# FFN tail of a fused attention kernel: the integer tiles turned by transposing transfers

### What is the reference?

```python
x = x + cross_attention(layernorm(x), ctx, mask)        # x: [8, 256, 256] f32, 16 heads
def act_quant(x):
    scale = 127.0 / clip(max(abs(x), axis=-1), EPS)
    return clip(round(x * scale), -128, 127) / scale
def bitlinear(x, w):                                    # w rounded to -1, 0, 1 times a scale
    return act_quant(x) @ weight_quant(w).T
g = bitlinear(layernorm(x), w_gate)                     # E = 256 -> I = 1024
u = bitlinear(layernorm(x), w_up)
h = square(relu(g)) * u
return x + bitlinear(h, w_down)                         # 1024 -> 256
```

### Which lines change?

The integers of x and of h are turned by `dma_start_transpose`, SBUF tile to SBUF tile, issued by SyncE; the TensorE transposes (`turn_x`, `turn_h`) and the copies out of PSUM (`xq_out`, `h_turned`) are gone. VectorE's `result` works on the tile three back, after the whole of `h_scale`, where it worked on the tile two back between the parts of `h_scale`. SyncE's loop of stores becomes a straight list in which each store stands ahead of the transposing transfers of that turn.

```diff
+            def load_x_turned(t):
+                s = t.mod(2)
+                sp.wait_ge(xq_ready, t.val(1, 1))
+                if t.i is not None or t.c >= 2:
+                    sp.wait_ge(gate_done, t.val(1, -1))
+                    sp.wait_ge(up_done, t.val(1, -1))
+                sp.dma_start_transpose(xq_tr[:, s, :, :], xq[:, t.mod(XQ_SLOTS), :]).then_inc(xq_tr_loaded[s], 16)
+
+            def load_h_turned(t):
+                s = t.mod(2)
+                sp.wait_ge(hq_ready, t.val(1, 1))
+                if t.i is not None or t.c >= 2:
+                    sp.wait_ge(down_done, t.val(1, -1))
+                sp.dma_start_transpose(hq_tr[:, s, :, :], hq[:, s, :]).then_inc(hq_tr_loaded[s], 16)
...
-            with sp.Fori(0, TILES // 2) as i:
-                for c in range(2):
-                    store(At(c, i, 2))
+            load_x_turned(At(0))
+            load_x_turned(At(1))
+            for t in range(TILES):
+                if t >= 3:
+                    store(At(t - 3))
+                if t + 2 < TILES:
+                    load_x_turned(At(t + 2))
+                load_h_turned(At(t))
+            for t in range(TILES - 3, TILES):
+                store(At(t))
...
 TensorE: inner(t, gate) and down(t) wait on the transfers; turn_x, turn_h removed
-                    pe.wait_ge(xq_tr_ready, t.val(1, 1))
+                    pe.wait_ge(xq_tr_loaded[t.mod(2)], t.div(2, 16, 16))
...
-                pe.wait_ge(hq_tr_ready, t.val(1, 1))
+                pe.wait_ge(hq_tr_loaded[t.mod(2)], t.div(2, 16, 16))
...
 ScalarE: xq_out removed from body
 VectorE:
-            def h_scale(t, res=True):
+            def h_scale(t):
...
-                if res:
-                    result(t + -2)
...
-            def body(t, res=True, lag=True):
+            def body(t, res=True):
                 hidden(t)
-                h_scale(t, res)
-                if lag:
-                    h_turned(t + -1)
+                h_scale(t)
+                if res:
+                    result(t + -3)
```

More of the change, by code:

```diff
@@ L59 @@
 XQ_SLOTS = 4
-X_BANK, H_BANK = 5, 4
 TURN_STEPS = (7, 8, 9, 10, 12, 13)
@@ L265, in build @@
         x_affine_ready, xq_ready, factor_ready = sem("x_affine_ready"), sem("xq_ready"), sem("factor_ready")
-        xq_turned, xq_tr_ready = sem("xq_turned"), sem("xq_tr_ready")
+        xq_tr_loaded = [sem(f"xq_tr_loaded{n}") for n in range(2)]
+        hq_tr_loaded = [sem(f"hq_tr_loaded{n}") for n in range(2)]
         gate_done, up_done = sem("gate_done"), sem("up_done")
         relu_read, relu2_ready, hid_ready, h_scale_ready = sem("relu_read"), sem("relu2_ready"), sem("hid_ready"), sem("h_scale_ready")
-        h_rounded, hq_ready, hq_turned, hq_tr_ready = sem("h_rounded"), sem("hq_ready"), sem("hq_turned"), sem("hq_tr_ready")
+        h_rounded, hq_ready = sem("h_rounded"), sem("hq_ready")
         down_done, y_ready = sem("down_done"), sem("y_ready")
@@ L535, in x_integers @@
                 if t >= XQ_SLOTS:
-                    pool.wait_ge(xq_turned, t + 1 - XQ_SLOTS)
+                    pool.wait_ge(xq_tr_loaded[t % 2], 16 * ((t - XQ_SLOTS) // 2 + 1))
                 pool.tensor_scalar(xq[:, t % XQ_SLOTS, :], xr, -ROUND, 1.0, ALU.add, ALU.mult).then_inc(xq_ready, 1)
@@ L541, in h_integers @@
                 if t >= 2:
-                    pool.wait_ge(hq_turned, t - 1)
+                    pool.wait_ge(hq_tr_loaded[t % 2], 16 * (t // 2))
                 pool.tensor_scalar(hq[:, t % 2, :], h_round[:, t % 2, :], -ROUND, 1.0, ALU.add, ALU.mult).then_inc(hq_ready, 1)
@@ L684, in step @@
                         max_out(At(s + 1))
-                    if u == 3 and s == STEPS_B - 1:
-                        xq_out(At(0))
                     if u == 4 and s % 2 == 0 and s in TURN_STEPS:
@@ L692, in step @@
                     attn_out(At(s // 2 - 1))
[L694 to L698, removed]
             def rectify(t):
@@ L718, in scale_h, with body @@
                                scale=hs[:, 2, bass.ds(t.val(), 1)]).then_inc(h_rounded, 1)
-            def body(t, more=True):
+            def body(t):
                 rectify(t)
                 square(t)
-                if more:
-                    xq_out(t + 1)
                 scale_h(t + -1)
@@ L740, in _ @@
             square(At(0))
-            xq_out(At(1))
             attn_out(At(B - 1))
@@ L751, in _ @@
             body(At(TILES - 2))
-            body(At(TILES - 1), False)
+            body(At(TILES - 1))
             scale_h(At(TILES - 1))
@@ L923, in step @@
                         turn_max(s + 1)
-                    if u == 2 and n + 1 == STEPS_B:
-                        turn_x(At(0))
                     if u == 2 and not odd and n in TURN_STEPS:
@@ L983, in body @@
                 inner(t, 1, hid_ready, up_done)
[L984 to L987, removed]
                 if more > 0:
@@ L1014, in _ @@
             turn_o(At(STEPS_B - 1))
-            turn_x(At(1))
             inner(At(1), 0, relu_read, gate_done)
@@ L1019, in _ @@
             project_out(At(B - 1))
-            turn_x(At(2))
             inner(At(2), 0, relu_read, gate_done)
@@ L1028, in _ @@
             for t in (TILES - 2, TILES - 1):
-                turn_h(At(t))
                 down(At(t))
@@ L1279, in h_scale @@
                 dve.reciprocal(hs[:, 2, at], hs[:, 1, at]).then_inc(h_scale_ready, 1)
[L1281 to L1285, removed]
             def result(t, i=None):
@@ L1294, in result @@
                                          ALU.mult, ALU.add).then_inc(y_ready, 1)
-            def body(t, res=True, lag=True):
+            def body(t, res=True):
                 hidden(t)
-                h_scale(t, res)
-                if lag:
-                    h_turned(t + -1)
-            body(At(0), res=False, lag=False)
+                h_scale(t)
+                if res:
+                    result(t + -3)
+            body(At(0), res=False)
             residual(At(B - 1))
@@ L1309, in _ @@
             furthest(At(B - 1))
-            body(At(2))
+            body(At(2), res=False)
             scales(slice(EARLY, TILES), 2)
@@ L1320, in _ @@
                 body(At(t))
-            result(At(TILES - 2))
-            h_turned(At(TILES - 1))
-            result(At(TILES - 1))
+            for t in range(TILES - 3, TILES):
+                result(At(t))
 NAMES = ["x", "ctx_1024", "mask_BxS2_ik0", "L0_xattn_Wq", "L0_xattn_bq", "L0_xattn_Wk", "L0_xattn_bk", "L0_xattn_Wv",
```

### What does the profiler show before the change?

How to read it: one execution, slowest core, us unless ns; L and a number is a source line. 1 busy time by engine, 2 the same in 40 slices (tenths; PEclk the granted TensorE clock), 3 DMA queues, 4 the chain that set the end, 5 groups by cost and what they waited for, 6 DMA issues and landing times.

```text
span 293.4 us, 5984 instructions
## 1 busy us (share of the span) xinstructions
PE 250.1 (85%) x1881; PEld 154.6 (53%) x1890; DVE 219.1 (75%) x439; ACT 185.0 (63%) x298; POOL 116.4 (40%) x198
## 2 busy tenths in 40 slices
PE   2887999896888899999999999959865498888955
PEld 2644555674545576657666666615543255544432
DVE  0879967777557689797969788760378979999982
ACT  3443855200578866677777858596778468988850
POOL 9211333450021214574765323234108336666431
PEclk9997999999689999999999999977999869999985
DMA  7953798899234325444342432000000010111111
GB/s 222 344 186 109 210 227 226 242 284 334 96 94 94 86 58 112 109 112 109 93 117 66 111 94 74 3 1 1 2 0 0 18 39 19 37 36 36 36 36 36
DMA packets 44808, 30.15 MB, mean 103 GB/s; under 512 B 3936, under 2 KB 44528, under 8 KB 44784
## 3 DMA queue, kind: packets, MB, share of 16 engines
q1 hardware_dynamic: 40560, 25.39, 32.1%
q10 hardware_dynamic: 4224, 4.46, 4.7%
HBM read 21.31 MB, written 8.39 MB: 101 GB/s over the span
## 4 chain that ended last, share of the span: by engine, by line
PE 50%; DVE 14%; issue 10%; ACT 8%; DMA 7%; SPq 6%; POOL 1%; DVEq 1%; ACTq 0%; POOLq 0%
PE banks L847 10%; PE banks L860 10%; PE banks L794 8%; PE banks L824 7%; DVE q_stack L1267 5%; PE banks L897 4%; SPq L348 3%; DMA c_in<-in_ctx 3%; PE banks L782 2%; DMA q_stack<-max_parts 2%; ACT split L650 2%; DMA q_parts<-split 2%; PE banks L873 2%; PE banks L960 2%; PE banks L978 2%
## 5 line engine op out<-in xcount | busy, mean ns | idle before, releaser
L650 ACT ACTIVATE split<-banks 128x512 f32<-128x512 f32 x128 | 72.8, 594 | 47.4 <-PE banks L847 46.8
L1149 DVE TENSOR_REDUCE neg_max<-banks 128x2 f32<-128x512 f32 x128 | 84.3, 685 | 23.3 <-PE banks L824 21.7
L847 PE MATMUL banks<-q_stack,k_stack 99*128 99x256 bf16 x256 | 51.7, 286 | 10.9 <-ACT split L650 6.8
L824 PE MATMUL banks<-k_stack,q_stack 97*128 97x256 bf16 x256 | 50.4, 279 | 1.1 <-DVE neg_max L1149 1.1
L960 PE MATMUL banks<-c_tr,c_in 128*128 128x512 bf16 x119 | 32.9, 398 | 14.3 <-DVE q_stack L1267 8.7
L847 PEld LDWEIGHTS banks<-q_stack,k_stack 99*128 99x128 bf16 x256 | 20.4, 100 | 33.1 <-ACT split L650 19.6
L860 PE MATMUL banks<-split,xn 128*32 128x256 f32 x512 | 36.0, 401 | 0.7 <-ACT split L650 0.7
L543 POOL TENSOR_SCALAR xn<-k_stack 128x1024 bf16<-128x1024 f32 x16 | 16.7, 1043 | 37.4 <-ACT k_stack L717 37.4
L824 PEld LDWEIGHTS banks<-k_stack,q_stack 97*128 97x128 bf16 x256 | 25.0, 100 | 7.8 <-DVE neg_max L1149 2.3
L960 PEld LDWEIGHTS banks<-c_tr,c_in 128*128 128x128 bf16 x128 | 10.4, 100 | 27.6 <-DVE q_stack L1267 11.5
L440 POOL TENSOR_SCALAR split<-rest 128x512 bf16<-128x512 f32 x16 | 11.6, 723 | 33.7 <-DVE rest L1105 33.6
(11 more groups left out here) (124 smaller groups left out, 434.1 us busy)
## 6 DMA issues: line engine op xcount, KB each, us to landing
k_parts<-split SPq DMA_DIRECT2D x8, 384.0 KB, 3.2
k_stack<-k_parts SPq DMA_DIRECT2D x16, 192.0 KB
k_stack<-k_parts SPq DMA_DIRECT2D x48, 64.0 KB
q_parts<-split SPq DMA_DIRECT2D x8, 384.0 KB, 4.0
q_stack<-q_parts SPq DMA_DIRECT2D x16, 192.0 KB
q_stack<-q_parts SPq DMA_DIRECT2D x48, 64.0 KB
c_in<-in_ctx SPq DMA_DIRECT2D x4, 512.0 KB, 5.8
out_x<-c_in SPq DMA_DIRECT2D x16, 128.0 KB, 1.7
```

The source lines that it names most:

```text
L650: act.activation(probs[:, u, :], bank(2 + u % 2), ACT.Exp, scale=SCALE).then_inc(exp_done, 1)
L824: ins = pe.matmul(bank(max_bank(s, u))[:, k * S:(k + 1) * S], q_stack[0:K_MAX, slot, h, qt * P:(qt + 1) * P], k_stack[0:K_MAX, slot, h, :] ...
L847: ins = pe.matmul(bank(2 + u % 2)[:, k * S:(k + 1) * S], k_stack[0:K_EXP, slot, h, kt * P:(kt + 1) * P], q_stack[0:K_EXP, slot, h, :], sta ...
L1149: dve.tensor_reduce(neg_max[:, s.mod(2), u // 4, 2 * (u % 4):2 * (u % 4) + 2], bank(max_bank(s, u)).rearrange("p (k n) -> p k n", k=2), AX ...
```

### How long did it take before?

| | us |
|---|---|
| median of 3 runs | 297.52 (295.09 to 299.61) |
| the profiled execution | 295.26, span 293.4 |

### What was expected?

The prediction took a two-tile ring of waits through SyncE's order to bound the FFN, at about 6 us a tile. 297.5 us plus 22 for pace, minus 1 at the start, plus 3 at the end gave about 321 us, range 305 to 346.

### Faster or slower?

Change in run time: +7.5%.

The changed kernel takes 319.62 us (median of 4 runs, 316.85 to 322.08) against 297.23 us (median of 4): ratio 1.075, 95% interval 1.063 to 1.086. One kernel's runs differ by a few per cent; ratios come from each kernel's faster group of runs, medians from all. The profiled span grew from 293.4 to 318.2 us.

What follows compares the result with a forecast made beforehand.

Steps and rivals of the forecast that it cites:

- the sum: Whole kernel: 297.5 + 22 - 1 + 3 us, for pace, start and end, makes about 321 us.
- the ring sets the pace: FFN: x's transfer for tile t+2 waits behind the store of t-3; the round of 7.3 us plus transfer spans two tiles.
- About 6 us a tile: FFN pace: 5.65 us plus 0.3 us for the clock, over 11 tiles from the fifth on, 22 us more.
- The transfer of x: SyncE's turning of 64 KB, queued near 256 KB of h: estimated at 4 us, lower bound 1.7 us.
- The store's issue, the small scale operations and the hand-overs: Within the FFN round: about 1.3 us, an estimate, given for two small scale operations and the hand-overs.
- The low clock: TensorE in the FFN, busy 3.1 of 5.65 us: a lower granted clock was to add 0.3 us a tile.
- What the prediction had without the clock: FFN pace from 7.3 us plus a 4 us transfer over two tiles: 5.65 us a tile.
- The route of the ring: FFN: from the gate product, 1.04 us, through ReLU, 1.00, and square, 1.06, to VectorE's product, 1.22 us.
- What VectorE alone would allow: VectorE in the FFN: without the 0.69 us copy, its own work would allow about 3.4 us a tile.
- The case for "not slower": FFN: transfer well under 1 us, 3.6 us a tile, 293 us; chances 0.04 faster by over 2%, 0.05 within 2%.
- the prediction's own ring: FFN round over two tiles, gate product through result with small operations and hand-overs: 7.3 us plus the transfer.
- The start and the end: The start gains 1 us from copies gone; the end loses 3 us turning h of the last tiles unhidden.

### Why was the prediction right, and where its terms were off?

The main cause is a ring of waits over two tiles that SyncE's program order closes: the transfer that turns x for tile t+2 is issued behind the store of tile t-3, whose result VectorE makes only at the end of body t, and with two slots of turned x nothing is fetched earlier. It raised the pace from 3.95 to 6.00 us a tile over eleven tiles, 22.6 of the 24.8 us by which the profiled span grew. With four slots of turned x, fetched three tiles ahead, and the same order, sizes and number of transfers the kernel took 294.25 us instead of 319.62. The mechanism was foreseen; that the sum came within 2 us of the measured time is in part luck, since several of its terms were off and cancelled.

- **That the ring sets the pace was right.** The prediction foresaw that the transfer of x waits behind the store, and a round of transfer, gate product, ReLU, square, product, maximum and result. The chain of waits of the changed kernel shows such rounds of 11.0 to 12.2 us for two tiles. With x alone turned by transfer the kernel took 324.76 us, with h alone 295.39 us: the part of the change that costs is the transfer of x in the ring, not that of h.

- **About 6 us a tile was right; three of its terms were off, and cancelled.** The transfer of x was put at 4 us. It lands 2.31 us after its issue, also with the transfers of h on the same queue. The store's issue, the small scale operations and the hand-overs were put at 1.3 us a round; at full clock a round of 10.42 us leaves 2.1 for them, beside 2.33 of transfer and 6.0 for the operations as the prediction had them. The low clock was put at 0.3 us a tile. With eight extra products, which nothing reads, in TensorE's wait of every second tile, the granted clock returned to 1.00 and the pace fell from 6.00 to 5.20 us: the clock is worth about 0.8 us a tile, and the kernel took 306.41 us (the pace is that of its profiled run, 311.71 us, the longest of its four; no trace shows whether it is lower in the others). What the prediction had without the clock, 5.65 us, was in truth 5.20; the errors of 0.45 and 0.5 us cancelled by luck.

- **The route of the ring at the low clock was missed.** The prediction passed from the gate product to ReLU and square. In the changed kernel TensorE's own order is longer: in one round gate 1.88, down product of an older tile 1.71, up product 1.72 us, 5.3 us together (4.1 to 5.3 over five rounds), against 1.88 plus about 2.2 for ReLU and square. That fits what the clock costs: three groups of products lie in the ring, not one. At full clock the chain goes by ReLU and square, as predicted. In the changed kernel four gate products of 512 columns took 1.89 us behind a wait of 3.9 us, and four up products 1.03 us three microseconds later in a run of work. By the Trainium skill, page "TensorE: Matmul & The Clock Gate", "Part 1: The HAM clock gate", the array runs at 1.2 or 2.4 GHz by how busy it has been recently; the trace agrees.

- **What VectorE alone would allow was wrong for most tiles.** The prediction took the 0.69 us copy off 4.0 us and had 3.4 us a tile left (the difference is 3.3, and elsewhere it reckoned with 3.6). With the ring opened by four slots VectorE still passed a tile in 3.96 us on average, as before. In its counted loop, tiles 6 to 13, the result, which had filled the wait between the maximum and the small scale operation, now stands alone behind them: from the reciprocal to the next product it is 0.82 us, where the copy had taken 0.71. Outside the loop, between tiles 14 and 15, it took 3.28 us against 3.70 before. There most of the saving is real, and in the loop it goes into longer issue times between the small operations; that is read off the traces, and no run without the loop tests it. It did not touch the forecast, since VectorE was not the limit; but it is why the kernel with four slots is only level with the kernel before (fastest runs 290.30 and 290.47 us).

- **The case for "not slower" could not have come out.** It had the ring at 3.6 us a tile with a transfer of well under 1 us; but the other 7.3 us of the prediction's own ring are 3.65 us a tile with no transfer at all. The transfer took 2.31 us.

- **The start and the end** were put at 1 us gained and 3 us lost. From the first tile's product to tile 4's, 3.3 us were gained (21.1 us instead of 24.4). The stretch after the last tile's product grew by 0.9 us. But the attention part ended 4.6 us later in the profiled run, which the prediction had no term for. So the sum, 2.2 us lost against 2, is luck.

- **How much was the clock and how much the waiting:** of the 25.4 us between 319.62 and 294.25 us, filling TensorE's idle time gave back 13.2 and left 12.2; the traces show 8.8 of the 13.2 as pace (11 x 0.80). A second ring stood just behind the first. With only the store moved behind the transfer of x, the kernel took 305.72 us, at 5.0 us a tile: the transfer of x then waited behind that of h, whose integers come after ReLU and square of the next tile on ScalarE, 10.3 us for two tiles.

What stays open: why the first tile's product came 4.6 us later in the changed kernel's profiled run (218.00 against 213.42 us). With only the store moved, a program that is the same up to tile 3, it came at 214.65 us. So a difference between two of these kernels' times can hold some 3 us that their edits have no part in; the paces, counted from tile 4 on, leave it out.

### What carries over to other kernels?

When a turn or a copy moves from an engine to a queue, write down what stands ahead of it in the issuing engine's program, and what that waits for: the ring's length over the number of tiles it spans is a lower bound of the pace, however short the transfer. A transfer that feeds the head of a pipeline wants to be issued well ahead of need, with enough slots to do so. Here two more slots were worth 25 us (22.5 of them pace), and moving the store alone 14 us (11.1 of them pace). The Trainium skill, page "DMA: Bandwidth & Descriptors", "Rules for kernel authors", advises to issue a DMA early and to wait on its semaphore late. The run with four slots, which fetches x one tile earlier, agrees: 294.25 against 319.62 us. And before counting an operation's time as saved, look at whether its neighbour had been filling a gap, and at straight tiles and loop tiles apart: a removed copy of 0.69 us gave 0.42 us a tile outside VectorE's loop and nothing in it.

### What did the runs show of the hardware?

- Turning 64 KB between SBUF tiles by transfer takes 2.3 us from issue to landing, 256 KB takes 3.0 us; each holds SyncE's queue for 1.17 and 1.23 us. Four times the data costs 0.7 us more. A plain store of 128 KB held it for 0.33 us, and for 0.57 us in the kernel with the store moved, where it stood right behind a transposing transfer; it landed in 1.7 us.
- TensorE's idle time was costly here, as its next products lay in the ring: eight extra products every second tile, which nothing reads, took the granted clock from 0.77 (239 to 305 us) to 1.00 (250 to 290 us) and made the kernel 13.2 us faster.
- The same VectorE operations stood further apart in a counted loop than written out: 0.33 to 0.42 against 0.12 us from the reciprocal to the result behind it, 3.96 to 4.54 against 3.28 us for a whole tile (kernel with four slots).
